# Where an attention kernel's projections are split into half and remainder: ScalarE and VectorE, or GpSimd from a staged copy

**Trace summary.** The page is one execution under the profiler, slowest core; times in us unless marked ns, Lnnn a source line. Parts: engine busy times, 40 slices in busy tenths (PEclk is TensorE's granted clock), DMA queues, the critical chain, the costliest instruction groups (busy, mean ns, idle before and its releaser), DMA issues. The chain is left out here.

```text
span 1428.4 us, 39322 instructions
## 1 busy us (share of the span) xinstructions
PE 1405.8 (98%) x14538; PEld 972.8 (68%) x14538; DVE 1120.5 (78%) x3005; ACT 1074.2 (75%) x2625; POOL 638.0 (45%) x920
## 2 busy tenths in 40 slices
PE   8999999999999999999999999998999999999998
PEld 7666766766666666766666676676667667666666
DVE  6777887887887887887887887767878778878875
ACT  5877777777777777777777777767777777777775
POOL 2344544544544544544444444443445445444442
PEclk9999999999999999999999999999999999999998
DMA  2000000000000000000000000100000000000001
GB/s 56 21 2 7 7 2 7 8 2 7 8 2 8 5 4 7 5 5 8 2 7 7 2 4 2 29 0 5 2 7 8 2 7 8 2 7 4 2 2 31
DMA packets 19581, 11.05 MB, mean 8 GB/s; under 512 B 7864, under 2 KB 19136, under 8 KB 19392
## 3 DMA queue, kind: packets, MB, share of 16 engines
q1 hardware_dynamic: 19392, 8.53, 2.2%
HBM read 7.48 MB, written 1.05 MB: 6 GB/s over the span
## 5 line engine op out<-in xcount | busy, mean ns | idle before, releaser
L407 POOL TENSOR_SCALAR a_prob<-a_prob,a_recip 128x128 f32<-128x128 f32 (+7 forms) x768 | 567.3, 752 | 699.8 <-DVE a_recip L688 698.8
L590 ACT ACTIVATE a_prob<-a_prob,a_neg_max 128x128 f32<-128x128 f32 (+7 forms) x768 | 595.2, 775 | 141.9 <-DVE a_neg_max L668 135.8
L668 DVE CUSTOM_DVE_ANT_0 a_prob<-scores,att_rel 128x128 f32<-128x128 f32 (+7 forms) x768 | 550.1, 754 | 119.7 <-PE scores L484 119.4
L528 PE MATMUL O<-a_PT,att_V 128*64 128x512 f32 (+3 forms) x2304 | 433.8, 498 | 0.0
L511 PEld LDWEIGHTS TP<-ident,a_prob 64*128 64x128 f32 x4040 | 249.2, 138 | 135.3 <-issue 127.8
L511 PE MATMUL TP<-ident,a_prob 64*128 64x64 f32 x4040 | 308.2, 230 | 0.9 <-POOL a_prob L407 0.7
L484 PE MATMUL scores<-a_Kh,a_Qh 64*128 64x512 f32 (+3 forms) x1152 | 287.2, 393 | 4.6 <-DVE a_Ql L656 2.8
L599 ACT ACTIVATE a_PT<-TP 128x128 f32<-128x128 f32 (+3 forms) x382 | 187.2, 490 | 104.6 <-PE TP L511 51.7
L484 PE MATMUL scores<-a_Kl,a_Qh 64*128 64x512 f32 (+3 forms) x1152 | 256.9, 345 | 0.0
L484 PE MATMUL scores<-a_Kh,a_Ql 64*128 64x512 f32 (+3 forms) x1152 | 251.9, 344 | 0.0
L528 PEld LDWEIGHTS O<-a_PT,att_V 128*64 128x64 f32 x2304 | 140.3, 136 | 161.4 <-issue 114.6
(11 more groups left out here) (125 smaller groups left out, 1613.4 us busy)
## 6 DMA issues: line engine op xcount, KB each, us to landing
x<-L_attn_inputs SPq DMA_DIRECT2D x4, 256.0 KB, 4.8
att_raw<-L_attn_W_qkv SPq DMA_DIRECT2D x16, 64.0 KB, 2.6
att_raw<-L_attn_W_qkv SPq DMA_DIRECT2D x32, 32.0 KB, 1.9
att_w_o<-L_attn_W_out SPq DMA_DIRECT2D x16, 64.0 KB, 2.0
out<-x SPq DMA_DIRECT2D x1, 1024.0 KB, 5.1
a_wv<-L_attn_W_qkv SPq DMA_DIRECT2D x1, 512.0 KB, 5.8
a_wv<-L_attn_Wv SPq DMA_DIRECT2D x1, 512.0 KB, 3.5
att_raw<-L_attn_Wq SPq DMA_DIRECT2D x8, 64.0 KB, 2.0
```

What stands on the lines that cost most here:

```text
L407: nc.gpsimd.tensor_scalar(p, p, self.recip[:, h, e % 4:e % 4 + 1], 0.0, ALU.mult, ALU.add)\
L528: mm = nc.tensor.matmul(core.O[h * D:(h + 1) * D, lo:512], self.V[:, b * QT + k, j * D:(j + 1) * D], self.PT[g][:, h, k, lo:512], start=(k ...
L590: nc.scalar.activation(p[:, 0:nk], p[:, 0:nk], ACT.Exp, bias=self.neg_max[:, h, e % 4:e % 4 + 1], scale=-1.0, accum_out=self.row_sum[:, h, ...
L668: nc.vector.tensor_tensor_reduce(out=self.prob[h][s % 4][:, 0:nk], in0=core.S[h][:, 0:nk], in1=self.rel[:, SEQ - nk:SEQ], scale=-slope / 8 ...
```

**Starting point.**

| | before |
|---|---|
| median of three runs | 1428.04 us |
| profiled execution, its own time | 1430.22 us |
| span of its profile | 1428.4 us |
| TensorE matmul busy | 1405.8 us (98%) |
| VectorE busy | 1120.5 us (78%) |
| ScalarE busy | 1074.2 us (75%) |
| GpSimd busy | 638.0 us (45%) |
| VectorE's remainders, one (keys, queries) | 0.670, 0.686 us |
| mean granted TensorE clock | 0.996 of full |

**Task.**

```python
qkv = inputs @ W_qkv
...
scores = jnp.einsum('bhqd,bhkd->bhqk', q, k) / math.sqrt(HEAD_DIM)
scores = scores + bias[None]
causal = pos[:, None] >= pos[None, :]
scores = jnp.where(causal[None, None], scores, -jnp.inf)
attn = jax.nn.softmax(scores, axis=-1)
out = jnp.einsum('bhqk,bhkd->bhqd', attn, v)
out = out.transpose(0, 2, 1, 3).reshape(B, S, Q_DIM)
return out @ W_out
```

**Patch.** Before, ScalarE writes the rounded half from the score bank and VectorE subtracts it from the same bank to get the remainder. After, ScalarE copies the whole projection to one of three float32 staging tiles, and GpSimd makes the half (a copy) and the remainder (a subtraction) from there, after its normalisation of tiles 0 to 3, which runs beside steps 2 to 5. Waits of TensorE that only guard a score bank now wait for ScalarE's copy (`taken`). The two projections ahead of the loop are split by VectorE. The weights of a later pair are split after tile 4 of the pair's first unit and not before tile 2 of it, and the probability tiles are cut to the width that each needs.

```diff
-        self.prob = [[sb(f"prob{h}{i}", [P, SEQ]) for i in range(4)] for h in range(2)]
+        self.stage = [sb(f"stage{k}", [P, 512]) for k in range(3)]
+        self.prob = [[sb(f"prob{h}{i}", [P, (5 + i) * P]) for i in range(4)] for h in range(2)]
...
+        late = {0: (0, 2), 1: (0, 3), 2: (1, 0), 3: (1, 1)}
         for e in range(self.n):
-            p = (e + 14) // (BATCH * QT)
-            if e % (BATCH * QT) == 2 and 2 <= p < self.pairs:
+            norm(e)
+            if e % QT in late:
+                ahead, m = late[e % QT]
+                if e // QT + ahead < self.units:
+                    self.split(pool, e // QT + ahead, m)
+            p = (e + 12) // (BATCH * QT)
+            if e % (BATCH * QT) == 4 and 2 <= p < self.pairs:
                 self.pool_weights(pool, p)
-            norm(e)
...
+    def split(self, eng, u, m):
+
+        r = self.split_count(u, m)
+        hi, lo = self.split_of(u, m)
+        wait(eng, self.taken, r + 1)
+        eng.tensor_copy(hi[:], self.stage[r % 3][:]).then_inc(self.split_hi, 1)
+        wait(eng, self.split_hi, r + 1)
+        eng.tensor_tensor(lo[:], self.stage[r % 3][:], hi[:].bitcast(F32), ALU.subtract).then_inc(self.split_lo, 1)
...
@@ tensor: project
-            if half == 0:
-                wait(pe, self.split_lo, self.split_count(u, m) - 2 + 1)
-            elif u > 0:
+            if half == 1 and u > 0:
                 wait(pe, self.maxed, 2 * (QT * u - 1) + m % 2 + 1)
             else:
-                wait(pe, self.split_lo, self.split_count(u, m) - 2 + 1)
+                wait(pe, self.taken, self.split_count(u, m) - 2 + 1)
...
@@ tensor: scores
-                            wait(pe, self.split_lo, self.split_count(u + 1, 1) + 1)
+                            wait(pe, self.taken, self.split_count(u + 1, 1) + 1)
...
@@ tensor: wait_spare
-                wait(pe, self.split_lo, self.split_count(u, 1 + t) + 1)
+                wait(pe, self.taken, self.split_count(u, 1 + t) + 1)
...
@@ scalar: project
-            wait(act, self.projects, self.split_count(u, m) + 1)
-            nc.scalar.activation(self.split_of(u, m)[0][:], core.S[m % 2][:, 512:1024], ACT.Copy)\
-                .then_inc(self.split_hi, 1)
+            r = self.split_count(u, m)
+            wait(act, self.projects, r + 1)
+            wait(act, self.split_lo, r - 2)
+            nc.scalar.activation(self.stage[r % 3][:], core.S[m % 2][:, 512:1024], ACT.Copy).then_inc(self.taken, 1)
...
@@ vector
-        def project(u, m):
-            hi, lo = self.split_of(u, m)
-            wait(dve, self.split_hi, self.split_count(u, m) + 1)
-            nc.vector.tensor_tensor(lo[:], core.S[m % 2][:, 512:1024], hi[:].bitcast(F32), ALU.subtract)\
-                .then_inc(self.split_lo, 1)
...
-            project(0, m)
+            self.split(dve, 0, m)
...
-            for pj in self.projected(s - 1)[:1]:
-                project(*pj)
...
-            for pj in self.projected(s - 1)[1:]:
-                project(*pj)
```

More of the change, by code:

```diff
@@ L240, in __init__ @@
         self.projects = sem("projected")
+        self.taken = sem("taken")
         self.split_hi = sem("split_hi")
```

**Predicted.** The prediction took TensorE to bound the kernel where the change acts. From 1428 us it added 7 for tile 4's waits and subtracted 4 for earlier freed score banks, giving 1431 us, range 1419 to 1446.

**Effect.** Run time went up by 0.68%.

The changed kernel takes 1438.53 us, the median of four runs (1436.33 to 1440.36), beside 1428.13 us for the kernel before in the same comparison. The ratio is 1.0068, with a 95% interval of 1.0056 to 1.0081: slower by 0.7%, some 10 us. The execution that was profiled took 1436.33 us, with a span of 1434.3 us.

A forecast was written before the change was run, and what follows sets the result against it.

The forecast's parts named there:

- VectorE's 130 us: Middle of the first loop: taking the 0.68 us remainder off VectorE 192 times gains nearly nothing directly, as TensorE is the limit.
- Earlier freed score banks: Beside tiles 0 to 2: VectorE's relief frees score banks earlier, a guessed gain of 0 to 0.15 us in each of 48 units.
- GpSimd's pair at 512 columns: GpSimd's copy about 0.6 us and subtraction about 1.2, about 1.95 us with two handovers, some 375 us in all.
- Tile 4 waits: Tile 4's scores need the second half's query remainder, ready at 507.57 us: TensorE waits 0.1 to 0.2 us, 48 times.
- All 48 units taken alike: Timings read in one unit were applied to 48: tile 4's wait 5 to 10 us, bank gain 0 to 0.15 us each.
- The sum: Whole kernel: 1428 + 7 - 4 = 1431 us, range 1419 to 1446; chances 0.3 faster, 0.22 within 0.2%, 0.48 slower.

**Why the prediction was right in direction and short in size.**

The main cause of the measured 10 us: each attention loop has a first unit and a last one that are not like its middle. There TensorE waits for the longer way of the projections (through a staging tile, and through GpSimd's queue), and behind the first unit's waits it runs at half clock for a while. The starts cost 1.6 us each, the last units 0.75 us each, the 42 middle units 1.4 us together, and the clock some 3.6 us. With the 12 projections of the first and last units that have the shortest time (all four of the first unit, two of the last) back on ScalarE and VectorE, and all others still on GpSimd, the ratio to the kernel before fell from 1.0068 to 1.0015.

The direction was right in part by luck. The path that the prediction followed, tile 4 of a middle unit, is worth 1.4 us in all, or 0.1%, and nothing was gained to set against it; most of the measured 0.7% arose where the prediction did not look.

- **TensorE bounds the loop, VectorE's 130 us are worth nothing by themselves.** Right for the middle of the loops. TensorE was busy for all of a 200 us stretch, and a middle unit took 27.00 us before. It takes 27.00 us too with half of VectorE's subtractions gone. VectorE's busy time fell by 100 us: 188 of the 192 subtractions moved, and records of neighbouring instructions overlap.
- **Earlier freed score banks give up to 0.15 us a unit back, 4 us in the sum.** Wrong: in the middle they give 0.00. In a middle unit of the changed kernel the matmuls up to tile 3 came no earlier in the unit than before, and with the second half's splits back on VectorE and the first half's left on GpSimd a unit takes 27.00 us and the kernel has a ratio of 1.0001. Only the second unit of each loop became shorter, 27.75 and 27.71 us instead of 27.92 and 27.90.
- **GpSimd's pair at 512 columns takes 1.95 us with its handovers.** Right: 0.61 + 1.28 us, and 1.93 us from the normalisation's end to the remainder. VectorE needs 0.43 and 0.69 us for the same. The Trainium skill ("GPSIMD Engine Reference", 4.1 Engine selection) has GpSimd about two times slower with two inputs and near line rate with one; the trace agrees for the subtraction, 1.28 against 0.69 us, and for the copy it shows 0.61 against 0.43.
- **Tile 4 waits 0.1 to 0.2 us in each of 48 units, 5 to 10 us.** This is the step that failed. The place was right, the size was not: in the middle a unit lost 0.03 us, 1.4 us in 42 units. The remainder was ready 2.87 us after the normalisation's start, as forecast (2.89), where tile 4's weight load had come at 2.86; but the last handover took 0.05 us, where the estimate put about 0.1, and of the 0.06 us by which the load came later the unit lost only 0.03. The last units lost 0.75 us each, since their step 2 has no projections that keep TensorE busy until the remainder is there. With GpSimd's full load on data that nobody reads, middle and last units were back at 27.00 and 25.42 us, so there it is this wait and not the load.
- **All 48 units taken alike.** The prediction read one middle unit and multiplied. The starts of the loops lost 1.63 and 1.58 us at full clock (the second with the waits filled by matmuls). The first scores waited 2.25 us instead of 1.41, as VectorE had to copy and subtract; with these two projections split as before, 0.86 us of loop 1's 1.63 were left, and those are GpSimd's. From the normalisation of tile 0 to that of tile 4 a first unit had 9.74 us, and GpSimd's queue now needs 11.85. In a test that took the awaited remainders of the first unit's second half from VectorE, with GpSimd busy for the same time in the same places, TensorE waited for the normalisations instead, and the ratio stayed at 1.0066.
- **The clock.** Not foreseen. It fell to half behind the loops' starts. Matmuls put into the waits, with the awaited results as late as before, kept it at 1.00 there and took the ratio from 1.0068 to 1.0043, 3.6 us (the intervals, 1.0056 to 1.0081 and 1.0029 to 1.0057, just touch). In the traces loop 2's start fell by it from 3.28 to 1.58 us.
- **The sum.** 1431 us was forecast and 1438.5 measured. By the marks of the profiled execution (GpSimd's normalisation of tile 7, once in each unit): starts 2 x 1.63, middle units 1.4, last units 1.5, clock 1.65, together 7.8 us. The profiled execution was the fastest of four (1436.33 us, 8.2 us above the median of the kernel before, mean granted clock 0.996; the others 1437.8 to 1440.4 at 0.990 to 0.993), so the rest up to 10 us is most likely more time at the low clock in the others; where in them was not seen, as they left no trace. With the waits filled, the marks add up to 6.4 us, and the ratio of 1.0043 is 6.1 us.
- **GpSimd's load as such.** In the middle it costs nothing: with the full load on scratch tiles a unit took 27.00 us. At the starts it does, through its order: 1.12 us at the start of loop 1, 1.52 us at that of loop 2, where the clock fell to 0.76 and 0.89 in two windows of 5 us, and a ratio of 1.0016.

**What to carry to other kernels.**

When a step's result moves to an engine with idle time, compare its new ready time with its reader's need in the first and the last round of the loop as well as in a middle one: rounds with less work beside them have less time to hide in. Where an engine works its queue in order, as GpSimd does here, everything queued behind the new work is delayed, so its idle share says less than the gap between the two items that it is put between. And a short new wait of TensorE may cost twice, once by itself and once by the clock after it.

**What the runs showed of the hardware that was not expected.**

The clock fell to 0.50 (in a window of 5 us) behind single waits of 2.24 and 1.57 us that lay some 8 us apart, while in the kernel before, with 1.41 us for the first of them and no wait for tile 4's remainder, it stayed at 1.00. It doesn't fall each time: the changed kernel has the same two waits in loop 1 (2.25 and 1.40 us), and there the clock stayed at 1.00. With the tile 4 wait replaced by waits for normalisations, it fell in loop 1 right behind the first scores' wait of 2.24 us and stayed up in loop 2 behind the same wait. With GpSimd's load on scratch tiles it fell in loop 2 behind waits of at most 0.80 us for the normalisations.

With GpSimd at 981 us of busy time instead of 638, VectorE's and ScalarE's most costly instructions kept their durations (maximum 754 ns, exponential 775 and 774 ns, copy 554 and 557 ns in the mean), so no contention between the engines is seen here.
